# Two batches per Lambda product with block-diagonal values, and running totals as two sliding sums

**Trace summary.** The page is one execution under the profiler, slowest core; times in us unless marked ns, Lnnn a source line. Parts: engine busy times, 40 slices in busy tenths (PEclk is TensorE's granted clock), DMA queues, the critical chain, the costliest instruction groups (busy, mean ns, idle before and its releaser), DMA issues.

```text
span 656.6 us, 13430 instructions
## 1 busy us (share of the span) xinstructions
PE 593.0 (90%) x3689; PEld 474.9 (72%) x3689; DVE 507.6 (77%) x1424; ACT 282.3 (43%) x693; POOL 301.9 (46%) x304
## 2 busy tenths in 40 slices
PE   2689999999999999995599999999999798999993
PEld 1468888888888888884357676777777686888882
DVE  7979889999999888876764797687788575677772
ACT  4322233333333332321324676656666733455551
POOL 3833335555555433310124678767766632233332
PEclk9799999999999999997566999889999999999997
DMA  8403566666655444455565645434440312222210
GB/s 288 32 0 93 175 194 195 195 196 196 191 185 188 153 152 152 152 162 156 115 183 97 125 102 140 102 93 108 97 104 30 92 47 63 66 58 74 70 51 5
DMA packets 127171, 80.01 MB, mean 122 GB/s; under 512 B 66548, under 2 KB 121485, under 8 KB 127126
## 3 DMA queue, kind: packets, MB, share of 16 engines
q1 hardware_dynamic: 122642, 72.89, 40.2%
q0 software_dynamic: 3296, 6.27, 3.0%
q10 hardware_dynamic: 1188, 0.30, 0.2%
HBM read 30.64 MB, written 49.33 MB: 122 GB/s over the span
## 4 chain that ended last, share of the span: by engine, by line
PE 33%; DVE 7%; DMA 4%; issue 3%; ACT 2%; SPq 2%; POOL 1%; ACTq 0%; DVEq 0%; POOLq 0%
PE PS L838 7%; PE PS L1421 4%; PE PS L859 4%; PE PS L1411 3%; PE PS L1390 3%; DVE P L1213 2%; PE PS L1399 2%; PE PS L846 2%; PE PS L1462 2%; PE PS L1488 1%; DMA v_pad<-W 1%; PE PS L1449 1%; DVE RUN L1231 1%; DMA KVT<-routed 1%; PE PS L1479 1%
## 5 line engine op out<-in xcount | busy, mean ns | idle before, releaser
L1213 DVE SCALAR_TENSOR_TENSOR P<-PS,QN 128x512 f32<-128x512 f32 x128 | 79.5, 682 | 29.9 <-PE PS L1390 29.9
L546 DVE SCALAR_TENSOR_TENSOR Z<-PS,Vt,Z 126x128 f32<-126x128 f32 x224 | 78.5, 351 | 8.7 <-PE PS L674 0.6
L674 PE MATMUL PS<-Wh,Ah 128*126 128x512 f32 x256 | 78.3, 428 | 0.0
L332 POOL TENSOR_TENSOR INCl<-INC,INCh 126x512 fp32r<-126x512 f32 x31 | 40.1, 1294 | 74.7 <-ACT INCh L409 74.7
L776 POOL DMA_INDIRECT out_h<-LC,KVT x39 | 38.0, 974 | 78.7 <-DVE LC L820 78.2
L674 PE MATMUL PS<-Wl,Ah 128*126 128x512 f32 x256 | 70.6, 398 | 3.5 <-DVE Wl L510 3.5
L674 PE MATMUL PS<-Wh,Al 128*126 128x512 f32 x256 | 70.3, 396 | 0.0
L838 PE MATMUL PS<-W1h,IM 128*128 x156 | 59.3, 421 | 2.2 <-issue 1.7
L674 PEld LDWEIGHTS PS<-Wl,Ah 128*126 128x126 f32 x256 | 48.2, 188 | 16.2 <-issue 3.9
L674 PEld LDWEIGHTS PS<-Wh,Al 128*126 128x126 f32 x256 | 47.7, 186 | 12.3
L449 ACT ACTIVATE XT<-PS 128x126 f32<-128x126 f32 x32 | 8.9, 277 | 107.9 <-PE PS L720 107.9
(11 more groups left out here) (223 smaller groups left out, 1507.1 us busy)
## 6 DMA issues: line engine op xcount, KB each, us to landing
routed<-nobody SPq DMA_DIRECT2D x30, 1170.0 KB, 5.3
IM<-v_pad SPq DMA_DIRECT2D x124, 72.0 KB
KVT<-routed SPq DMA_DIRECT2D x39, 130.0 KB, 2.1
WRW<-in_w SPq DMA_DIRECT2D x16, 256.0 KB, 3.0
R<-h_rows SPq DMA_DIRECT2D x16, 129.9 KB
W1l<-in_wsig SPq DMA_DIRECT2D x4, 512.0 KB, 8.3
WR<-in_w SPq DMA_DIRECT2D x8, 256.0 KB, 4.4
q_raw<-QS SPq DMA_DIRECT2D x32, 63.0 KB
```

Source lines behind the costliest of these rows:

```text
L332: pool.tensor_tensor(INCl[:], INC[:], INCh[:].bitcast(f32), ALU.subtract).then_inc(incl_ready, 1)
L546: ins = dve.scalar_tensor_tensor(Z[:, u], psU[h][:, d], sc, Z[:, u], ALU.mult, ALU.add)
L674: ins = pe.matmul(out, a, w, start=(n == 0), stop=(n == len(turn) - 1))
L1213: ins = dve.scalar_tensor_tensor(P[:, b, HV * h:HV * h + HV], psC[2 * pair + hb], 0.0, QN[:, g % 2, b:b + 1].broadcast_to([128, HV, SP]), ...
```

**Starting point.**

| what | value |
|---|---|
| time, median of 3 runs (lowest, highest) | 667.22 us (662.63, 670.72) |
| profiled execution: its own time, its span | 660.11 us, 656.6 us |
| mean granted clock of TensorE | 0.946 of full speed |
| TensorE busy | 593.0 us, 90% |
| VectorE busy | 507.6 us, 77% |
| ScalarE busy | 282.3 us, 43% |
| GpSimd busy | 301.9 us, 46% |

**Computes.**

```python
k = jax.nn.softmax((x @ Wk + bk).reshape(b, DU, DK, t), axis=-1)
v = _bn((x @ Wv + bv).reshape(b * t, DU * DK), gv, betav).reshape(b, DU, DK, t)
lam_c = jnp.einsum('bukt,buvt->bkv', k, v)
Yc = jnp.einsum('bhkt,bkv->bhvt', q, lam_c)
...
logits = xf @ gate_w.T
wts, idx = jax.lax.top_k(logits, K)          # K = 1
comb = jnp.einsum('nke,nk->ne', jax.nn.one_hot(idx, E, dtype=xf.dtype), wts)
```

**Change tried.** Time steps of two batches now share the 128 partitions, 64 each. Keys are laid out so, and the values get a second axis h that is zero where the batch is not its own, so one product over 128 rows gives the Lambda of two batches side by side. The turn is done by products with parts of the identity matrix, which write the two halves of the partitions. The routing keeps a buffer CB of three rows of zeros, the total so far and the four new choices; one reduction sums four sliding windows of four rows for the totals before each tile, another the last five rows for the next total.

```diff
-        KT, VT = KVT[0:S, 0].rearrange("p (b k) -> p b k", b=NB), KVT[0:S, 1].rearrange("p (b j r) -> p b j r", b=NB, j=4)
-        KH = sb("KH", [S, 2, GB, NH, DK])
+        KVH = sb("KVH", [128, 2048])
+        KT = KVH[:, 0:NB * DK // 2].rearrange("p (b k) -> p b k", b=NB // 2)
+        VT = KVH[:, NB * DK // 2:3 * NB * DK // 2].rearrange("p (b h j r) -> p b h j r", b=NB // 2, h=2, j=4)
+        KH = KVH[:, 3 * NB * DK // 2:2 * NB * DK].rearrange("p (u b h k) -> p u b h k", u=2, b=GB // 2, h=NH)
...
-        RUN = sb("RUN", [TOK, NT + 1, E])
+        CB, PRE = sb("CB", [TOK, 2, 8, E]), sb("PRE", [TOK, 2, 4, E])
+        OH = CB[:, :, 4:8]
...
-            for x in (VN[:, :, 0:1], VN[:, :, SP:SP + 2]):
+            for x in (VN[:, :, 0:1], VN[:, :, SP:SP + 2], KSP[:, :, S:SP], VT[:]):
                 pool.memset(x, 0.0).then_inc(vp_set, 1)
...
             for h in range(2):
-                act.activation(VT[:, 32 * h:32 * h + 32], psVT[h][0:S, :].rearrange("p (b r j) -> p b j r", r=4, j=4), ACT.Copy).then_inc(kvt_ready, 1)
+                act.activation(VT[64 * h:64 * h + 64, :, h], psVT[64 * h:64 * h + 64, :].rearrange("p (b r j) -> p b j r", r=4, j=4), ACT.Copy).then_inc(kvt_ready, 1)
             act.wait_ge(kv_done, 2)
-            for h in range(2):
-                act.activation(KT[:, 32 * h:32 * h + 32].rearrange("p b k -> p (b k)"), psKT[h][0:S, :], ACT.Copy).then_inc(kvt_ready, 1)
+            act.activation(KT[:].rearrange("p b k -> p (b k)"), psKT[:, :], ACT.Copy).then_inc(kvt_ready, 1)
...
-                    act.activation(KH[:, w], KT[:, (k + 1) * GB:(k + 2) * GB].unsqueeze(2).broadcast_to([S, GB, NH, DK]),
+                    act.activation(KH[:, w], KT[:, (k + 1) * GB // 2:(k + 2) * GB // 2].unsqueeze(2).broadcast_to([128, GB // 2, NH, DK]),
...
-                dve.wait_ge(run_ready, m + 1)
-                for t in range(4):
-                    ins = dve.tensor_tensor(RUN[:, 4 * m + t + 1], RUN[:, 4 * m + t], oh[:, t], ALU.add)
-                    if t < 3:
-                        L.link(ins)
-                ins.then_inc(run_ready, 1)
+                dve.wait_ge(run_ready, 2 * m + 1)
+                cb = CB[:, m % 2]
+                upto = bass.AP(cb.tensor, cb.offset, [cb.ap[0], [E, 4], [1, E], [E, 4]])
+                dve.tensor_reduce(PRE[:, m % 2], upto, AX.X, ALU.add).then_inc(run_ready, 1)
+                dve.tensor_reduce(CB[:, (m + 1) % 2, 3], cb[:, 3:8].rearrange("p t e -> p e t"), AX.X, ALU.add).then_inc(run_ready, 1)
...
             def turn(to, x, lo):
+                ones = ident.rearrange("p (b h k) -> p h b k", h=2, k=DK)
                 for q in range(G8):
-                    ins = pe.transpose(to[q // 4][0:S, 128 * (q % 4):128 * (q % 4) + 128], x[:, q, lo:lo + S], ident)
+                    for h in range(2):
+                        ins = pe.matmul(to[64 * h:64 * h + 64, 64 * q:64 * q + 64], x[:, q, lo:lo + SP], ones[:, h], start=True, stop=True)
                 ins.then_inc(kv_done, 1)
...
                 pe.wait_ge(oh_ready, m + 1)
-                pe.wait_ge(run_ready, m + 2)
+                pe.wait_ge(run_ready, 2 * m + 3)
                 pe.matmul(psRs[m], K[0:TOK, K_LR:K_LR + TOK], OH[:, m % 2], start=True, stop=False)
-                ins = pe.matmul(psRs[m], K[0:TOK, K_ONE:K_ONE + TOK], RUN[:, 4 * m:4 * m + 4], start=False, stop=True)
+                ins = pe.matmul(psRs[m], K[0:TOK, K_ONE:K_ONE + TOK], PRE[:, m % 2], start=False, stop=True)
...
-                    for b in range(GB):
-                        ins = pe.matmul(psL[:, b], KH[:, w, b].rearrange("p h k -> p (h k)"), VT[:, (k + 1) * GB + b].rearrange("p j r -> p (j r)"), start=True, stop=True)
+                    for b in range(GB // 2):
+                        ins = pe.matmul(psL[:, 2 * b:2 * b + 2], KH[:, w, b].rearrange("p h k -> p (h k)"),
+                                        VT[:, (k + 1) * GB // 2 + b].rearrange("p h j r -> p (h j r)"), start=True, stop=True)
                     ins.then_inc(lam_done, 1)
```

More of the change, by code:

```diff
@@ L730, in _, with experts @@
             run_steps(pe, step, after={0: second_levels, 1: last_level})
-def experts(m, ctx, sem, KVT, P, IM, LC, shared):
+def experts(m, ctx, sem, KVH, P, IM, LC, shared):
     K, ident, PS, OF, RO, W1h, W1l, W2 = (m[n] for n in "K ident PS OF RO W1h W1l W2".split())
@@ L738, in experts @@
     IC = I // 128
-    XS = KVT[:].rearrange("p a n -> p (a n)")[:, 0:XB * ROW].rearrange("p (k c) -> p k c", k=XB)
+    XS = KVH[:, 0:XB * ROW].rearrange("p (k c) -> p k c", k=XB)
     flat, wide = P[:].rearrange("p b v s -> p (b v s)"), IM[:].rearrange("p u q n -> p (u q n)")
@@ L881, in middle @@
         P = sb("P", [128, GB, DK, SP])
-        flat, n_k = W2[:].rearrange("p e i h f -> p (e i h f)"), G8 * S
-        KR, KS = (flat[:, n * n_k:(n + 1) * n_k].bitcast(f32).rearrange("p (g s) -> p g s", g=G8) for n in range(2))
+        flat, n_k = W2[:].rearrange("p e i h f -> p (e i h f)"), G8 * SP
+        KR = flat[:, 0:G8 * S].bitcast(f32).rearrange("p (g s) -> p g s", g=G8)
+        KSP = flat[:, n_k:2 * n_k].bitcast(f32).rearrange("p (g s) -> p g s", g=G8)
+        KS = KSP[:, :, 0:S]
         VR = flat[:, 2 * n_k:2 * n_k + G8 * SP].bitcast(f32).rearrange("p (g s) -> p g s", g=G8)
@@ L892, in middle @@
         PQ = sb("PQ", [128, 2, S])
-        KVT = sb("KVT", [128, 2, NB * DK])
-        KT, VT = KVT[0:S, 0].rearrange("p (b k) -> p b k", b=NB), KVT[0:S, 1].rearrange("p (b j r) -> p b j r", b=NB, j=4)
-        KH = sb("KH", [S, 2, GB, NH, DK])
+        KVH = sb("KVH", [128, 2048])
+        KT = KVH[:, 0:NB * DK // 2].rearrange("p (b k) -> p b k", b=NB // 2)
+        VT = KVH[:, NB * DK // 2:3 * NB * DK // 2].rearrange("p (b h j r) -> p b h j r", b=NB // 2, h=2, j=4)
+        KH = KVH[:, 3 * NB * DK // 2:2 * NB * DK].rearrange("p (u b h k) -> p u b h k", u=2, b=GB // 2, h=NH)
         WPh, WPm, W36 = sb("WPh", [100, 128], f32r), sb("WPm", [100, 128]), sb("W36", [100, 128], f32r)
@@ L911, in middle @@
         WR2 = sb("WR2", [128, 2, IC, F])
-        LG, OH, RK = sb("LG", [TOK, 2, 4, E]), sb("OH", [TOK, 2, 4, E]), sb("RK", [TOK, 4, E])
+        LG, RK = sb("LG", [TOK, 2, 4, E]), sb("RK", [TOK, 4, E])
         lmax, top, eq = sb("lmax", [TOK, 4]), sb("top", [TOK, 4]), sb("eq", [TOK, 4, E])
-        RUN = sb("RUN", [TOK, NT + 1, E])
+        CB, PRE = sb("CB", [TOK, 2, 8, E]), sb("PRE", [TOK, 2, 4, E])
+        OH = CB[:, :, 4:8]
         posf, POS = sb("posf", [TOK, 4]), sb("POS", [TOK, NT], i32)
@@ L952, in middle @@
         psV = PS[7][:, 0:2 * DK].rearrange("p (a c) -> p a c", a=2)
-        psKT, psVT = PS[6:8], PS[4:6]
+        psKT, psVT = PS[6], PS[4]
         def load_im(eng, g, cs=range(2)):
@@ L967, in middle @@
         on_sp, on_pool, on_act, on_dve, on_pe = experts(
-            m, ctx, sem, KVT, P, IM, LC, (scattered, lam_done, table_ready, lg_ready, bs_ready, pos_ready, w2_lo))
+            m, ctx, sem, KVH, P, IM, LC, (scattered, lam_done, table_ready, lg_ready, bs_ready, pos_ready, w2_lo))
         block = ctx.enter_context(nc.Block())
@@ L1089, in _ @@
             load_im(act, 0, (1,))
+            act.wait_ge(vp_set, 4)
             act.wait_ge(kv_done, 1)
             for h in range(2):
-                act.activation(VT[:, 32 * h:32 * h + 32], psVT[h][0:S, :].rearrange("p (b r j) -> p b j r", r=4, j=4), ACT.Copy).then_inc(kvt_ready, 1)
+                act.activation(VT[64 * h:64 * h + 64, :, h], psVT[64 * h:64 * h + 64, :].rearrange("p (b r j) -> p b j r", r=4, j=4), ACT.Copy).then_inc(kvt_ready, 1)
             act.wait_ge(kv_done, 2)
-            for h in range(2):
-                act.activation(KT[:, 32 * h:32 * h + 32].rearrange("p b k -> p (b k)"), psKT[h][0:S, :], ACT.Copy).then_inc(kvt_ready, 1)
-            act.wait_ge(kvt_ready, 4)
+            act.activation(KT[:].rearrange("p b k -> p (b k)"), psKT[:, :], ACT.Copy).then_inc(kvt_ready, 1)
+            act.wait_ge(kvt_ready, 3)
             def gelu(g, h):
@@ L1203, in _ @@
             split(slice(1, 4), 1)
-            dve.tensor_copy(RUN[:, 0], K[0:TOK, K_RUN:K_RUN + E]).then_inc(run_ready, 1)
+            L.link(dve.memset(CB[:, :, 0:3], 0.0))
+            dve.tensor_copy(CB[:, 0, 3], K[0:TOK, K_RUN:K_RUN + E]).then_inc(run_ready, 1)
             L.link(dve.memset(ones_e[:], 1.0))
@@ L1372, in turn @@
             def turn(to, x, lo):
+                ones = ident.rearrange("p (b h k) -> p h b k", h=2, k=DK)
                 for q in range(G8):
-                    ins = pe.transpose(to[q // 4][0:S, 128 * (q % 4):128 * (q % 4) + 128], x[:, q, lo:lo + S], ident)
+                    for h in range(2):
+                        ins = pe.matmul(to[64 * h:64 * h + 64, 64 * q:64 * q + 64], x[:, q, lo:lo + SP], ones[:, h], start=True, stop=True)
                 ins.then_inc(kv_done, 1)
+            pe.wait_ge(vp_set, 4)
             pe.wait_ge(vn_ready, 2)
@@ L1378, in _ @@
             pe.wait_ge(w36_k_ready, 2)
-            turn(psKT, KS, 0)
+            turn(psKT, KSP, 0)
```

(9 more changed lines are left out.)

**Outcome.** The kernel now needs 2.6% less time.

| what | before | after |
|---|---|---|
| time, median of 10 runs (lowest, highest) | 669.02 us (659.37, 670.74) | 646.91 us (644.57, 651.5) |
| profiled execution: its own time, its span | 660.11, 656.6 us | 644.04, 642.2 us |
| mean granted clock of TensorE | 0.946 | 0.957 |
| busy: TensorE, VectorE | 593.0, 507.6 us | 579.1, 503.3 us |
| busy: ScalarE, GpSimd | 282.3, 301.9 us | 277.9, 302.2 us |

The kernel became faster: the ratio is 0.974 with a 95% interval of 0.9691 to 0.9789. The ratio leaves disturbed runs out, so it is not quite the quotient of the two medians. Applied to 669 us it is a gain of some 17 us; the forecast was 7.

What follows compares the result with a forecast made beforehand. The prediction took the middle stage's chain of waits to run mostly through TensorE. Gains of 4.5 + 4 + 0.5 less 1 made 8 us, of which 7 were kept: 660 us, range 653 to 667.

Steps and rivals of the forecast that it cites:

- The totals' term: Running totals at the four early choices: two unlinked sums replace four chained additions, about 1 us a pair, 4 us gained.
- the sum: The prediction's addition of its gains and losses in the middle stage: 4.5 + 4 + 0.5 - 1 = 8 us, 7 kept.
- Lambda's term: Lambda products on TensorE: two of four records replace four products of eight records a group, 4.5 us gained in all.
- The smaller terms: The key expansion on ScalarE, 0.5 us gained, and the turns of values and keys, about 1 us lost.
- The key expansion: Key expansion on ScalarE: claimed to halve, worth half a microsecond gained.
- The turns: Sixteen fp32 products replace eight transposes of 1.97 us: estimated 3.9 us a turn, about 1 us of loss showing.
- the rival by which they would cost 16 us: The turns' 64 records cost 0.25 us each, delaying first convolutions and v_pad stores: 673 us; slower by over 1%: chance 0.07.

**Why the prediction was right in direction and too small.**

**The main cause.** The gain has two parts, and the second hangs on the first. The first is a wait that the change removes by the form of its instruction. VectorE's additions of the running totals read two operands from SBUF, the memory where the kernel keeps its buffers, and at each of the four early choices of experts one of the four was held while GpSimd worked on SBUF (0.167 us by the median, 1.37 at the most in the kernel before, 4.22 with the new Lambda and the old additions). TensorE idled after each of these choices, and after some of them its clock fell as well. The second is Lambda's shorter products, which shorten every step once that wait is gone. With the new Lambda and the old additions the kernel took 672.36 us; with the same four steps, each still waiting for the one before, written as reductions, which read one operand, it took 646.12 us, as the whole change does (646.91). The Trainium skill, "SBUF — State Buffer", section "Who interferes with whom", says that a VectorE instruction with two SBUF inputs contends with a GpSimd instruction that reads SBUF, and that one input does not. The traces agree: 1.37 and 4.22 us against never more than 0.172 for the same sum with one input. It is the operands and not the addition: in the kernel before, additions with one operand in PSUM, where TensorE's products land, took 0.42 or 0.43 us every time, beside GpSimd's arithmetic too.

**The totals' term: 4 us.** The prediction made the totals 1.4 us shorter at each of the four early choices, let TensorE's idle 0.98 us there come through as 1 us, and so counted 4 us in all. The length of the new sums was right: 0.37 and 0.21 us, partly overlapped, against an estimate of 0.5. The reason was wrong: the prediction charged the 1.97 us to four chained additions, where three short ones and one hold stood; late in the same kernel, with GpSimd out of the way, the four take 0.77 us. And the step that failed is the next one, by which TensorE's idle 0.98 us was worth 1 us. With the sums put in alone the kernel gained about 7 us (ratio 0.9894). In the profiled runs six pairs of steps, each with one choice of experts, went from 136.3 to 131.2 us.

**What was missing from the sum: TensorE's clock.** In the kernel before, the idle gaps after the four early choices were 0.77, 0.99, 1.00 and 0.98 us. After the last two the granted clock fell to the lower level (1.2 GHz), and the two pairs that began so took 24.1 and 23.0 us, where an early pair at full clock took 22.5 and a late one 21.9. When those gaps were filled with products nobody reads, the hold staying as it was, the six pairs took 133.2 us, the early ones all at full clock, and the kernel gained some 5 us (ratio 0.992). So much of what the sums brought was clock, the rest the wait itself; the intervals of the two runs overlap, so the split is rough. The Trainium skill, "TensorE: Matmul & The Clock Gate", section "What's actually happening", says that the gate follows how busy the engine has lately been. The trace agrees as far as it goes: in these pairs the clock fell only at such gaps, but at two of the four it did not fall.

**Lambda's term: 4.5 us.** Eight records became four, and a group's products on the chain went from 0.77 to about 0.36 us, as forecast. But the prediction counted only the groups that lay on the chain of waits as it stood, and added this term to the others as if it did not depend on them. With the old additions the new Lambda cost time: 672.36 against 666.5 us (ratio 1.0146). The traces show why: Lambda ends sooner, ScalarE and then GpSimd go on without a pause, so the addition was held over four GpSimd operations and TensorE idled up to 4.4 us; the order of these steps was read from the traces and not tested by itself. Once the hold is gone TensorE sets the length of every pair, and Lambda takes 131.2 us down to 125.6 in six pairs: 0.93 us a pair, some 7 us over eight. The runs agree: 655.05 us with the sums alone, 646.91 with Lambda too.

**The smaller terms.** The key expansion went from 0.62 to 0.41 us, not to half; no run separates its worth. The turns were charged 1 us and cost nothing: 32 records took 1.98 us where eight transposes took 1.97. So the rival by which they would cost 16 us and bring 673 us did not come about. The prediction named no rival in which one half of the change is a loss without the other.

**What stays open.** The sums (7 us) and Lambda on top of them (8 us) make up some 15 of the 17 us that were measured; the rest is within the spread of the runs and was not traced. Of the 14.4 us between the two profiled spans, 4.4 lie in the first steps, where the clock returned at about 351 us in the trace after and at 356 in the trace before. The profile with the new Lambda and one-input additions had the lower clock there until about 356 us too, and that kernel took the same time in all (646.12 us), so this is not put down to the change.

**What to carry to other kernels.**

Look at the largest duration of a short VectorE instruction beside its median: a hold hides in busy time and not in idle time, and a sum of two SBUF operands next to a busy GpSimd can be written as a reduction over two rows of one buffer. One such instruction is left in the kernel after: the comparison that opens each choice takes 0.56 to 0.60 us beside a subtraction of GpSimd's and 0.19 elsewhere; what its hold costs was not tried. Before a neighbour of such an instruction is made faster, ask which pause let it through; here a faster Lambda closed the pause and turned a gain into a loss. And price an idle gap of TensorE by what follows it too, since the clock may fall with it.

**What the runs showed of the hardware that was not expected.**

VectorE did not get its turn between GpSimd operations that followed each other closely: one addition waited over four of them, 4.22 us, and ended 0.23 us after the fourth, by a short pause. VectorE's instructions with two SBUF operands were not held beside GpSimd's scatter of rows: the comparisons and the choice itself took 0.19 us there, as elsewhere. In the kernel before, TensorE's clock fell to the lower level after idle gaps of 1.00 and 0.98 us and not after gaps of 0.77 and 0.99; a pair of steps that began at the lower clock took 24.1 us, one at full clock 22.5. Products with 64 stationary and 64 moving columns whose results go to the two halves of the partitions in turn came at 1.98 us / 32 = 0.06 us a record, against 0.25 us (1.97 / 8) for the transposes of 63 by 128 columns that they replace, both at a granted clock of 0.50; whether the two halves overlapped was not tried.
